# Heads of a delta-rule attention: outputs made transposed, the root-mean-square factor applied at the addition, and a new order on every engine

**Profile.** How to read it: one execution, slowest core, us unless ns; L and a number is a source line. 1 busy time by engine, 2 the same in 40 slices (tenths; PEclk the granted TensorE clock), 3 DMA queues, 4 the chain that set the end, 5 groups by cost and what they waited for, 6 DMA issues and landing times. The chain is left out here.

```text
span 1797.4 us, 26903 instructions
## 1 busy us (share of the span) xinstructions
PE 1535.6 (85%) x10344; PEld 1131.5 (63%) x10344; DVE 1107.7 (62%) x1950; ACT 669.7 (37%) x1252; POOL 446.4 (25%) x724
## 2 busy tenths in 40 slices
PE   3895899999999999999999999758999467666777
PEld 3553677777777777877777777745565356344543
DVE  3696475766676667657666766342233652867994
ACT  1452454345444443544454444112111131535440
POOL 0082450821704606308127000000000110002220
PEclk7898889889988988898899889788999767787898
DMA  1443313014023113140231110043000000000000
GB/s 44 124 141 115 79 57 102 12 58 112 25 66 80 56 39 76 57 106 8 80 90 48 44 53 7 1 188 125 0 1 0 10 10 1 1 1 1 0 1 24
DMA packets 107466, 91.78 MB, mean 51 GB/s; under 512 B 86032, under 2 KB 92688, under 8 KB 104272
## 3 DMA queue, kind: packets, MB, share of 16 engines
q1 hardware_dynamic: 107344, 90.11, 17.0%
HBM read 69.62 MB, written 20.47 MB: 50 GB/s over the span
## 5 line engine op out<-in xcount | busy, mean ns | idle before, releaser
L1601 PE MATMUL ps<-xT,wf 128*128 128x512 f32 x640 | 304.3, 607 | 29.6 <-DVE hd_qT L1150 13.7
L1601 PEld LDWEIGHTS ps<-xT,wf 128*128 128x128 f32 x640 | 115.0, 194 | 146.5 <-issue 102.9
L1964 DVE SCALAR_TENSOR_TENSOR hd_bp<-ps,w,hd_E 128x512 f32<-128x512 f32 (+1 forms) x256 | 137.3, 610 | 50.6 <-issue 26.0
L1531 POOL TENSOR_SCALAR_AFFINE_SELECT hd_cbc<-hd_cbc 128x256 f32<-128x256 f32 x64 | 26.1, 407 | 519.1 <-DMA hd_kT<-kT_d 482.5
L1150 DVE SCALAR_TENSOR_TENSOR hd_vT<-ps,wf,hd_vT 128x510 f32<-128x510 f32 (+2 forms) x192 | 140.1, 743 | 8.3 <-ACT hd_vT L1851 3.8
L1248 POOL TENSOR_TENSOR h_inv_inv<-h_inv_inv,h_inv_prod 128x31 f32<-128x31 f32 (+15 forms) x217 | 121.5, 560 | 17.0
L1682 PE MATMUL ps<-hd_wo,hd_gT 128*128 128x256 f32 x512 | 123.0, 384 | 2.3 <-DVE x L2035 2.3
L276 PE MATMUL ps<-xT,gate 128*128 128x512 f32 x256 | 113.8, 599 | 5.8 <-PEq L161 5.8
L2028 DVE SCALAR_TENSOR_TENSOR hd_gT<-ps,hd_nwh,hd_sz 128x512 f32<-128x512 f32 x64 | 48.0, 749 | 112.6 <-PE ps L1672 112.6
L1245 POOL TENSOR_TENSOR h_inv_prod<-h_inv_low,h_inv_inv 128x31 f32<-128x31 f32 (+15 forms) x217 | 110.0, 507 | 17.5
L1682 PEld LDWEIGHTS ps<-hd_wo,hd_gT 128*128 128x128 f32 x512 | 95.6, 192 | 27.2 <-issue 13.4
(11 more groups left out here) (287 smaller groups left out, 3414.2 us busy)
## 6 DMA issues: line engine op xcount, KB each, us to landing
hd_cbc<-crow_d SPq DMA_DIRECT2D x16, 1024.0 KB, 6.1
wf<-in_wf SPq DMA_DIRECT2D x16, 646.0 KB, 4.0
kT_d<-ks_kc SPq DMA_DIRECT2D x16, 512.0 KB, 3.1
hd_kT<-kT_d SPq DMA_DIRECT2D x16, 512.0 KB, 7.7
hd_Z<-invT_d SPq DMA_DIRECT2D x64, 64.0 KB, 4.4
hd_wo<-in_wo SPq DMA_DIRECT2D x16, 256.0 KB, 4.2
gate<-in_gate SPq DMA_DIRECT2D x1, 4096.0 KB, 15.4
h_inv_gram<-gram_d SPq DMA_DIRECT2D x28, 128.0 KB, 7.4
```

Of the source, the lines that this page charges most:

```text
L1601: last = nc.tensor.matmul(k.ps[:, g, :], wf[e][:, at:at + P], k.xT[:, c, g * BANK:(g + 1) * BANK], start=c == 0, stop=c == KT - 1)
L1964: last = nc.vector.scalar_tensor_tensor(out=out[:, b, v], in0=k.ps[:, bank + c, 0:2 * n].rearrange("p (n t) -> p n t", n=2), scalar=col(k. ...
```

**Old kernel.**

| what | value |
|---|---|
| median of three runs | 1797.86 us |
| the profiled execution's own time | 1799.07 us |
| its span | 1797.4 us |
| TensorE busy | 1535.6 us (85%) |
| VectorE busy | 1107.7 us (62%) |
| ScalarE busy | 669.7 us (37%) |
| GpSimd busy | 446.4 us (25%) |
| mean granted TensorE clock | 0.87 |

**Computes.**

```python
q = l2norm(qkv_c[..., :QD]); k = l2norm(qkv_c[..., QD:2 * QD])
v = qkv_c[..., 2 * QD:].reshape(Bq, Tq, NK, P, DV)      # P = 2 value heads
def step(S, inp):
    Sk = jnp.einsum('bhi,bhipj->bhpj', k_t, S)
    dv = b_t[..., None] * (v_t - Sk)
    S = S * d_t[:, :, None, :, None] + jnp.einsum('bhi,bhpj->bhipj', k_t, dv)
    return (S, jnp.einsum('bhi,bhipj->bhpj', q_t, S))
rms = jax.lax.rsqrt(jnp.mean(out * out, axis=-1, keepdims=True) + EPS_RMS)
out = out * rms * norm_w
y = jnp.einsum('btd,cd->btc', out * jax.nn.silu(z), W_out)
```

**Modification.** The outputs of the heads are computed with `U` as the stationary operand, so that they come out with the head's width on partitions. They are gated straight from PSUM by `sz` and `nwh` into `gT`, one buffer per sequence. Their squares, taken by ScalarE, are summed over partitions on TensorE with a matrix `sel` of 1/DV, for each sequence into a band of 32 partitions of bank 7; the sums of squares of q go to the other half of each band. These rows are copied, transposed, copied again, and GpSimd makes the factor with a power of -0.5. The two value heads' projections by `wo` are no longer accumulated; VectorE multiplies each by its factor as it adds it to `x`. The order on TensorE, ScalarE, VectorE and GpSimd is new: z's projections move to the head that they belong to, and the steps of the inversion alternate with projections, transposes of v and output projections.

```diff
-            def norms_q(e, h, first=False):
-                pe.wait_ge(q_square, h + 1)
-                for i in range(TILES):
-                    last = nc.tensor.matmul(k.ps[:, 6, i:i + 1], square[:, i * P:(i + 1) * P], k.ones[:, 0:1], start=True, stop=True)
-                last.then_inc(qn_ready, 1)
...
-            def turn(h, q, bank_free):
-                pe.wait_ge(*bank_free)
-                pe.wait_ge(scaled, B * h + q + 1)
-                for v in range(PV):
-                    for c in range(2):
-                        at = (v * 2 + c) * P
-                        last = nc.tensor.transpose(k.ps[:, 6, at:at + P], O[:, q, v, c, :], k.ident[:])
-                last.then_inc(turned, 1)
...
+            def sum_squares(h):
+
+                if h == 0:
+                    pe.wait_ge(sel_ready, 4)
+                if h > 0:
+                    pe.wait_ge(added, B * h)
+                pe.wait_ge(q_square, h + 1)
+                pe.wait_ge(o_square, B * (h + 1))
+                band = lambda b: k.ps[b * BLK:(b + 1) * BLK, 7, :].rearrange("p (v t) -> p v t", v=PV)
+                for b in range(B):
+                    nc.tensor.matmul(band(b), sel[:, 0], osq[:, b], start=True, stop=False)
+                for b in range(B):
+                    last = nc.tensor.matmul(band(b), sel[:, 1], square[:, b * T:(b + 1) * T].unsqueeze(1).broadcast_to([P, PV, T]), start=False, stop=True)
+                last.then_inc(summed, 1)
+
+            def turn_sums(h):
+                pe.wait_ge(rows_out, h + 1)
+                for j in range(2 * PV):
+                    last = nc.tensor.transpose(k.ps[:, 7, j * P:(j + 1) * P], rows[:, j * P:(j + 1) * P], k.ident[:])
+                last.then_inc(sums_turned, 1)
...
-                        last = nc.tensor.matmul(k.ps[:, 7, c * C:(c + 1) * C], gT[q % 2][:, v, c * P:(c + 1) * P], wo[e][:, v, :], start=v == 0, stop=v == PV - 1)
+                        last = nc.tensor.matmul(k.ps[:, 6 + c, v * C:(v + 1) * C], gT[b][:, v, c * P:(c + 1) * P], wo[e][:, v, :], start=True, stop=True)
                 last.then_inc(y_ready, 1)
...
-                        nc.tensor.matmul(k.ps[:, 2 + b, at:at + P], bp0[:, b, v, 1, 0:P], U[:, b, 0, v, :], start=True, stop=True)
-                        nc.tensor.matmul(k.ps[:, 2 + b, at + P:at + 2 * P], bp0[:, b, v, 1, P:T], U[:, b, 0, v, :], start=True, stop=False)
-                        last = nc.tensor.matmul(k.ps[:, 2 + b, at + P:at + 2 * P], bp1[:, b, v, 1, :], U[:, b, 1, v, :], start=False, stop=True)
...
+            def attend(h, b):
+
+                pe.wait_ge(u1_out, 2 * h + 1 + b // 2)
+                for v in range(PV):
+                    at = v * T
+                    nc.tensor.matmul(k.ps[:, 2 + b, at:at + T], U[:, b, 0, v, :], bp0[:, b, v, 1, :], start=True, stop=False)
+                    last = nc.tensor.matmul(k.ps[:, 2 + b, at + P:at + T], U[:, b, 1, v, :], bp1[:, b, v, 1, :], start=False, stop=True)
+                last.then_inc(o_ready, 1)
+
+            def body(m, e, prev, nxt):
...
+                grams(m, e, h, 0)
+                project_z(0, e, h, 0)
+                grams(m, e, h, 1)
+                if prev:
+                    sum_squares(h - 1)
+                project_z(0, e, h, 1)
+                grams(m, e, h, 2)
+                turn_v(h, 0)
+                if prev:
+                    turn_sums(h - 1)
+                grams(m, e, h, 3)
+                turn_v(h, 1)
+                project_z(1, e, h, 0)
+                level1_right(m, e, h, every[:-2 * PV])
+                level1_right(m, e, h, every[-2 * PV:])
+                turn_v(h, 2)
+                turn_v(h, 3)
+                project_z(1, e, h, 1)
+                level1_left(e, h, 0)
+                level1_left(e, h, 2)
                 if nxt:
-                    project_v(1, e1, h1)
+                    project_q(m1, e1, h1, 0)
+                level2_right(e, h)
                 if prev:
-                    turn_outputs(h - 1, 2)
...
+                    output(*before, 0)
+                level2_left(e, h)
+                if nxt:
+                    project_q(m1, e1, h1, 1)
+                solve_first(e, h)
+                if nxt:
+                    project_v(0, e1, h1, 0)
                 if prev:
...
+                    output(*before, 1)
+                carry(h)
+                if nxt:
+                    project_v(0, e1, h1, 1)
+                solve_second(e, h)
                 if prev:
...
+                    output(*before, 2)
                 if nxt:
...
+                    project_v(1, e1, h1, 0)
+                attend(h, 0)
+                attend(h, 1)
                 if prev:
...
+                    output(*before, 3)
+                attend(h, 2)
+                attend(h, 3)
                 if nxt:
...
+                    project_v(1, e1, h1, 1)
...
+            def gate_outputs(h, b):
+                if b == 0:
+                    dve.wait_ge(sz_ready, 4 * (h + 1))
+                dve.wait_ge(o_ready, B * h + b + 1)
+                if h > 0:
+                    dve.wait_ge(y_ready, B * (h - 1) + b + 1)
+                nc.vector.scalar_tensor_tensor(out=gT[b][:], in0=k.ps[:, 2 + b, :].rearrange("p (v t) -> p v t", v=PV), scalar=nwh[:, 0:1],
+                                               in1=sz[:, :, b * T:(b + 1) * T], op0=ALU.mult, op1=ALU.mult).then_inc(gT_ready, 1)
+
+            def add_outputs(e, h, b):
+
+                if b == 0:
+                    dve.wait_ge(inv_ready, h + 1)
+                dve.wait_ge(y_ready, B * h + b + 1)
+                if h > 0:
+                    dve.wait_ge(added, B * (h - 1) + b + 1)
+                for v in range(PV):
+                    for c in range(2):
+                        i, j = 2 * b + c, 2 * v + c
+                        if v:
+                            dve.wait_ge(add_step, 2 * (B * h + b) + c + 1)
+                        last = nc.vector.scalar_tensor_tensor(out=k.x[:, i, :], in0=k.ps[:, 6 + c, v * C:(v + 1) * C], scalar=inv[e][:, j, b:b + 1],
+                                                              in1=k.x[:, i, :], op0=ALU.mult, op1=ALU.add)
+                        if not v:
+                            last.then_inc(add_step, 1)
+                last.then_inc(added, 1)
```

More of the change, by code:

```diff
@@ L1479, in heads @@
-        ssq, ms, inv, tmp, floor, nwh = two("ssq", [P, TILES]), sb("ms", [P, 16]), sb("rms", [P, 16]), sb("tmp", [P, 16]), sb("floor", [P, TILES]), sb("nwh", [P, 1])
+        R, U, gT = sb("R", [P, B, 2, PV, P]), sb("U", [P, B, 2, PV, P]), [sb(f"gT{b}", [P, PV, T]) for b in range(B)]
+        osq = k.xn[:].rearrange("p i c -> p (i c)").rearrange("p (b v t) -> p b v t", b=B, v=PV)
+        sel, rows, nwh = sb("sel", [P, 2, BLK]), sb("rows", [P, BANK]), sb("nwh", [P, 1])
+        ms, inv, floor = two("ms", [P, 2 * PV, 2 * B]), two("inv", [P, 2 * PV, B]), sb("floor", [P, 2 * PV, B])
@@ L1495, in heads @@
         G = 2
+        V_BANK = (6, 6, 7, 6)
         TAP0 = KT * FRONT * P
@@ L1520, in _, with inverse_rms @@
                 nc.gpsimd.memset(E[b][:], 0.0).then_inc(pads, 1)
+            nc.gpsimd.memset(sel[:, 0, 0:BLK // 2], 1.0 / DV).then_inc(sel_ready, 1)
+            nc.gpsimd.memset(sel[:, 0, BLK // 2:BLK], 0.0).then_inc(sel_ready, 1)
+            nc.gpsimd.memset(sel[:, 1, 0:BLK // 2], 0.0).then_inc(sel_ready, 1)
+            nc.gpsimd.memset(sel[:, 1, BLK // 2:BLK], 1.0).then_inc(sel_ready, 1)
+            nc.gpsimd.memset(neghalf[:], -0.5).then_inc(neghalf_ready, 1)
+            def inverse_rms(e, h):
+                pool.wait_ge(sums_out, h + 1)
+                both = ms[e][:].rearrange("p j (b s) -> p j b s", s=2)
+                nc.gpsimd.tensor_scalar(floor[:], both[:, :, :, 1], NORM_EPS2, RMS_EPS, ALU.max, ALU.mult).then_inc(floor_ready, 1)
+                pool.wait_ge(floor_ready, h + 1)
+                nc.gpsimd.tensor_tensor(floor[:], floor[:], both[:, :, :, 0], ALU.add).then_inc(mean_ready, 1)
+                pool.wait_ge(mean_ready, h + 1)
+                if h >= 2:
+                    pool.wait_ge(added, B * (h - 1))
+                nc.gpsimd.tensor_tensor(inv[e][:], floor[:], neghalf[:], ALU.pow).then_inc(inv_ready, 1)
             def mask(m, e, h):
@@ L1602, in project, with project_q, project_v, project_z @@
                 last.then_inc(done, 1)
[L1604 to L1625, removed]
-            def norms_q(e, h, first=False):
-                pe.wait_ge(q_square, h + 1)
-                for i in range(TILES):
-                    last = nc.tensor.matmul(k.ps[:, 6, i:i + 1], square[:, i * P:(i + 1) * P], k.ones[:, 0:1], start=True, stop=True)
-                last.then_inc(qn_ready, 1)
+            def project_q(m, e, h, g):
+                if g == 0:
+                    pe.wait_ge(wf_loaded[e], 16 * (m + 1))
+                if h > 0:
+                    pe.wait_ge(sz_ready, 4 * h - 2 + g + 1)
+                project(0, e, g, q_proj)
+            def project_v(v, e, h, g):
```

(258 more changed lines are left out.)

279 lines of the change are left out of this document (69 added, 210 removed).

**Predicted.** TensorE was taken to bound the stage of the heads. Less work (1.7 us), filled waits (1.8) and regained clock (3) gave 6.5 us per head, 97 over 15 heads, from 1797.9 to about 1702; predicted 1703 us, range 1640 to 1768.

**Outcome.** Change in run time: +0.86%.

| what | before | after |
|---|---|---|
| median | 1798.12 us (4 runs, 1794.31 to 1802.83) | 1815.64 us (4 runs, 1811.46 to 1817.53) |
| span of the profiled execution | 1797.4 us | 1809.8 us |
| stage of the heads | 154.9 to 1172.9 us: 1018.0 us | 157.0 to 1181.4 us: 1024.4 us |
| TensorE busy in that stage | 960.1 us | 907.4 us |
| TensorE not busy in that stage | 57.9 us | 117.0 us |

The ratio is 1.0086, with a 95% interval of 1.0057 to 1.0114: slower by 0.9%. The stage runs from the first projection by `wf` to the end of the last addition to `x`; "not busy" is its length less TensorE's busy time. TensorE's busy time fell by 52.7 us, as a change of this kind should make it, and its time not busy grew by 59.1 us. The code behind the stage is untouched and its span grew too, from 624.5 to 628.4 us.

A forecast was written before the change was run, and what follows sets the result against it.

The forecast's parts named there:

- the term of the waits: TensorE in a head: of 3.5 us of waits, half expected to be filled by the new order, 1.8 us.
- TensorE sets the pace, and a slow stretch at 1.2 GHz lies in the inversion: Stage of 16 heads: TensorE busy 56.5 of 60 us; about 12 us busy at clock 0.50 while triangular blocks are inverted.
- 1.7 us less work per head: TensorE per head: 16 output transposes (2.4 us) and q's norm matmuls (1.8) go; four transposes (0.6), eight matmuls (1.9) come.
- VectorE loses 10 us and gains 4 a head, off the path: VectorE per head: loses some 10 us of normalising, gains 4 in additions, without setting the pace.
- Half of the waits are filled: TensorE's waits in a head, for ScalarE's copy (1.24 us) and a convolution (1.46), 3.5 in all: 1.8 us won.
- Half of the low clock comes back, 3 us a head: Inversion stretch, about 688 to 703 us: 6 us would be saved at the high clock; half, 3 us, expected back.
- 6.5 us per head: Sum of less work, filled waits and regained clock for each head; 15 heads give 97 us.
- The strongest way to slower is dense work at the low clock: Inversion stretch: clock still falls, 11.5 us of dense work takes twice as long; 4.8 us more a head, 1870 us; slower 0.09.

**Why the prediction was wrong.**

The main cause of the slowdown is a wait that the change made and that stands in none of its lines. The DMA queue's program, unchanged, issues the next head's loads behind a wait for the z projections; the new order of TensorE moves z's projections from the head before into the middle of their own head, so in the heads shown the loads start 19.5 us into a head in place of 1 us ahead of it. ScalarE's new order puts the first decay of the next head, which needs these loads, ahead of the copy of `t2`, and TensorE waits 6.9 us on the mean for that copy in 14 heads, 96.2 us in all. With these loads moved ahead of the wait, and nothing else, the kernel took 1671.2 us, where the changed kernel took 1815.6 and the kernel before 1798 to 1801.

The step that failed is the term of the waits. The forecast added up, for each head, 1.7 us of work less, 1.8 us of waits filled and 3 us of clock won back, 6.5 us in all. In the stage of the heads TensorE's busy time did fall by 52.7 us, 3.5 us for each of 15 heads where the work and the clock were to give 4.7; but its time not busy grew by 59.1 us, 3.9 us a head lost where 1.8 were to be won.

Point by point:

- "TensorE sets the pace, and a slow stretch at 1.2 GHz lies in the inversion": right. The stage of the heads had a mean clock of 0.89 before; with the loads moved ahead it has 0.99.
- "1.7 us less work per head" (transposes and norms of q out, sums of squares in): right by its rows, though the total doesn't show it. The eight sums take 2.1 us where 1.9 were estimated, so the bands of 32 partitions do run side by side. The Trainium skill, "TensorEngine Tiling (Array Packing)", section "Available Configurations", lists 128x32 as four tiles; the trace agrees, with four such matmuls in 1.06 us. The sum left out that the matmuls of the outputs get shorter as well: 92.7 us in ten heads before, 78.4 after, 1.4 us a head. Yet of the 52.7 us by which the busy time of the stage fell, an estimated 39 to 45 are clock (below), which leaves 8 to 14 us, under 1 us a head, for less work; where the rest of it went, no run shows.
- "VectorE loses 10 us and gains 4 a head, off the path": right. Its busy time in the stage fell from 656.5 to 574.9 us, 5.1 us in each of 16 heads; with the loads moved ahead it was 571.6 of 883.4 us.
- "Half of the waits are filled": this step failed. TensorE's time not busy in the stage went from 57.9 us to 117.0 us. The waits that I read from the old trace were indeed filled: they are absent from the changed kernel's list. What I didn't do was to follow the semaphore of the projection that moved, `z_proj`, to everyone who waits on it, the DMA queue among them. With the loads moved ahead the time not busy is 21.7 us, so more than half would have been filled.
- "Half of the low clock comes back, 3 us a head": about the right size in the changed kernel, but by luck. Summed over the stretches at 0.50, TensorE was busy for 209 us of the stage at that level before, and for 119 us after. By what the same work took at either level (64x64 matmuls 3.64 and 2.08 us, a projection 3.78 and 1.88 us) these 90 us are worth an estimated 39 to 45 us, 2.6 to 3.0 us a head. But it was not half of the old stretch that stayed: in the head shown after the change, the inversion ran at 1.00 up to the new wait, and TensorE, having stood still for 7 us, ran the next stretch at 0.50. With the loads moved ahead 23 us at the low level are left, so the forecast was too careful without the wait.
- "6.5 us per head": from the start of the second head to that of the last, heads follow each other at 61.4 us on the mean before (mostly 60.0 us, as in the head that was read for the prediction, and 62.9 us in turn), at 62.7 us in the changed kernel, and at 53.2 us with the loads moved ahead. So the plan was worth 8.2 us per head, more than forecast, and the late loads took 9.6 back. With the loads moved ahead the 1671.2 us lie inside the range that was stated, 1640 to 1768 us.
- "The strongest way to slower is dense work at the low clock": not the cause. Behind the wait it did happen, one projection of four records took 3.78 us where it takes 1.88 at the full clock; but TensorE spent less busy time at the low level in the stage than before, 119 us and not 209. Between the changed kernel and the one with the loads ahead, 95.3 of 141.0 us in the stage are waits, and 45.7 are busy time at a lower clock. The prediction gave 0.09 to a slower kernel, with this as the strongest way to it; the wait that did make it slower is not in the prediction.

The order on ScalarE is the link: with the decay moved behind the inversion's copies and the loads left late, the kernel took 1748.6 us, and the wait at the copy of `t2` was gone. The rest of the loss lies in even heads, where the inversion's loads are late as well: with decay rows and keys alone moved ahead it took 1709.5 us. From the second head to the second last, odd heads took 53.2 to 53.7 us in both of these kernels, and even heads 62.8 to 64.4 us with the decay moved and 56.8 to 59.7 us with decay rows and keys ahead, save the last even head, which loads nothing for an inversion and took 53.2. The Trainium skill, "Perfetto Trace Analysis", section "Tensor Engine Instruction (MATMUL, LD_WEIGHTS)", says that ScalarE, VectorE and GpSimd keep strictly to their order. The trace agrees: in the head shown, the copy of `t2` started at 715.07 us, behind a decay that had waited 7.74 us, though TensorE had finished what it needed by about 707 us.

What stays open: the code behind the heads took 624.5 us in the trace of the kernel before and 628.4 us in that of the changed kernel, and 631.7 to 634.9 us in the three experiments, with the same 2320 instructions of TensorE and a clock of 0.84 against 0.82 or 0.83. No run was made to explain these 4 to 10 us. The changed kernel was not timed beside the three experiments; the kernel before took 3 us more there than beside the changed kernel, which is small against the 144 us won back.

**What to carry to other kernels.**

When a producer moves in one engine's order, look up every wait on its semaphore in all programs, the DMA queue's first: a wait that was always met before can become the one that sets when loads start. Loads that depend on nothing recent belong ahead of waits in their queue. In an engine that copies for a bottleneck, an instruction that hangs on a load should not stand ahead of a copy that the bottleneck needs next, unless the load is known to be early.

**What the runs showed of the hardware.**

- Stretches of small matmuls need not run at the low clock. With projections and transposes between them and no long wait, the 32x32 and 64x64 matmuls ran in a stage whose granted clock was 0.99 on the mean of 883.4 us. Before, they ran one group after the other, with pauses for ScalarE's copies (0.76 and 1.24 us in the head at 675 us); there the clock fell to 0.50 within the second group of 32x32, and the 64x64 matmuls ran at 0.50. Whether the work put between them or the missing pauses made the difference, no run separates.
- TensorE stood still from 709 to 715.8 us; its granted clock fell within that time (0.71 on the mean of 713 to 716 us) and was 0.50 until about 724 us: 32 records of 64x64 took 3.64 us where they take 2.08 at 1.00.
- Four matmuls of 128x32 by 512 columns into four bands of one bank took 1.06 us; two full-width matmuls of 512 columns take 1.88.
- A power of 16 elements per partition took GpSimd 2.93 us, where its multiply and add of the same shape took 0.28 and 0.22. It was not on the path here.
